# A graph-attention kernel: pairs of turns, then pairs of score tiles, in four of the six heads

## The chip, the core and the metric

The kernel runs on one core of a Trainium2 chip. The core's engines work side by side, each through its own list of instructions in order: TensorE (matmuls, called PE in the profile), VectorE (DVE), ScalarE (ACT), GpSimd (POOL) and SyncE (SP, which issues the DMA transfers). They keep each other in step by semaphores: an instruction raises one when it is done, and another engine waits for its count. The metric is device time of one execution in microseconds (us), lower is better; the time of a kernel is the median of its runs.

## What is computed

Sixteen graphs with 512 nodes and 384 features go through two layers. Each normalises its input, applies a ReLU and adds its result to the input. The first is attention in six heads of 64 under the graph's adjacency mask, the second a graph attention in twelve heads of 32 with a gate. The part that the change touches is the first:

```python
q = _heads(seq_inputs @ Wq + bq)
k = _heads(seq_inputs @ Wk + bk)
v = _heads(seq_inputs @ Wv + bv)
scores = jnp.einsum('bhqd,bhkd->bhqk', q, k) / np.sqrt(HEAD_SIZE)
bias = jnp.where(graph_mask, 0.0, NEG)[:, None]
probs = jax.nn.softmax(scores + bias, axis=-1)
ctx = jnp.einsum('bhqk,bhkd->bhqd', probs, v)
```

## The kernel before

All 16 graphs ("batches") run one after the other in a loop; every engine has its own listing for one batch, written out by hand, and the order in it is the order in which the engine works. Nothing else schedules the work. A graph's 512 nodes are four tiles (or chunks) of 128.

A head of the first layer goes through these steps, each with its engine and line:

- TensorE multiplies queries and keys into a score tile of 128 by 512, two matmuls that add up (`scores`, L1083 and L1084). There are two banks for score tiles, taken in turn.
- VectorE adds the mask, takes the row maximum and leaves the masked scores in one of two buffers (`maxima`, L771). It frees the bank for the tile after the next one.
- ScalarE takes the exponent with the row sum (`exps`, L533).
- VectorE inverts the head's row sums (`inverse`, L776), and GpSimd multiplies the four tiles by them (`normalise`, L356).
- TensorE turns the probabilities chunk by chunk (`turn_probs`, L1094): four transposes of 128 by 128 fill one of two banks, even chunks the first, odd chunks the second. The first chunk waits for GpSimd's four tiles one by one.
- VectorE copies the even chunks out of their bank (`pT_copy`, L786), ScalarE the odd ones (`pT_copy`, L545), which frees the bank for the chunk after the next.
- TensorE multiplies the turned probabilities with the values, two heads at a time (`context`, L1113).

The heads overlap: while head h is turned, the scores of head h + 2 are made, for h = 0 to 3. The score tiles of heads 0 and 1 are made in the batch before, beside its last stage, and heads 4 and 5 are turned beside context products. On TensorE the order of a batch is: heads 0 and 1 with the query product of heads 4 and 5 between them, then their key product, a turn of the mask, the context products of heads 0 and 1, a second turn of the mask, then heads 2 and 3, then heads 4 and 5. The second turn of the mask (L1123) waits until VectorE has split the keys (`qk_low`, L757), since both use the same bank.

VectorE's order in one of the four heads is a copy of chunk 0, in some heads a reciprocal, two maxima, (in head 1 the query split,) a copy of chunk 2 and two maxima. ScalarE's is a copy of chunk 1, two exponents, a copy of chunk 3, two exponents. GpSimd normalises one head after the other; the normalisation of head 1 stands behind the output additions of the batch before (`add_out`, L421 and L423).

The waits of the two functions that change places, each before its first matmul:

```python
pe.wait_ge(smax_ready, START + g * NH0 * TT + n - 1)       # scores: maximum two tiles ago
pe.wait_ge(probs_ready, b * NH0 * TT + h * TT + t + 1)     # turn_probs, chunk 0: normalised
pe.wait_ge(pT_ready[c % 2], START + b * NH0 * 2 + (h * TT + c) // 2)   # turn_probs: bank copied
```

Of the kernel before, what the change touches and what calls it, by code (L numbers as in the profile page):

```python
# [35 lines left out]
TT = N // P  # L36
# [46 lines left out]
def build(nc, x, adj, wq, wk, wv, wf, w1, hw, bc, bf, hb, wsd, ident, pick_in, out):  # L83
    with ExitStack() as ctx:
# [163 lines left out]
        def bank_of(g, *name):  # L248
            return work[place(g, *name)[0]]
# [5 lines left out]
        def drained(eng, g, *name):  # L255

            bank, before, _ = place(g, *name)
            eng.wait_ge(work_drained[bank], START + before + 1)
# [756 lines left out]
        def _(pe):  # L1015
# [45 lines left out]
            def query_key(g, p, name):  # L1061
                by_feature(g, name, "w" + name, p)
# [4 lines left out]
            def scores(g, h, tiles=range(TT)):  # L1067
                s, i = (h // 2) % 2, h % 2
                for t in tiles:
                    n = h * TT + t  # L1070
                    if i == 0 and t == 0:
                        drained(pe, g, "q", h // 2)
                        drained(pe, g, "k", h // 2)
                        pe.wait_ge(k_twice, (g * NPAIR + h // 2 + 1) * 2)
                    if n < 2:

                        if not isinstance(g, int):
                            pe.wait_ge(edge_ready, START + g * STEPS * (HG - 1) - 2 + n)
                    else:

                        pe.wait_ge(smax_ready, START + g * NH0 * TT + n - 1)
                    q = qs[:, s, i, t * P:(t + 1) * P]
                    nc.tensor.matmul(score[n % 2][:], q, kh[:, s, i], start=True, stop=False)  # L1083
                    nc.tensor.matmul(score[n % 2][:], q, kl[:, s, i], start=False, stop=True).then_inc(score_full, 1)  # L1084

            def turn_probs(b, h, c):

                for t in range(TT):
                    if c == 0:
                        pe.wait_ge(probs_ready, b * NH0 * TT + h * TT + t + 1)  # L1090
                    if t == 0:

                        pe.wait_ge(pT_ready[c % 2], START + b * NH0 * 2 + (h * TT + c) // 2)
                    ins = nc.tensor.transpose(turn[c % 2][:, t * P:(t + 1) * P], probs[h % 3][:, t, c * P:(c + 1) * P],  # L1094
                                              ident_f[:])
                ins.then_inc(turn_full, 1)

            def context(b, p, c):

                if p == 0 and c == 0:  # L1100

                    pe.wait_ge(num_drained, START + b * NG)

                    drained(pe, b, "v", TT - 2)
                    drained(pe, b, "v", TT - 1)
                if p == 2 and c == 0:

                    pe.wait_ge(ctx_ready, b * NPAIR + 1)

                pe.wait_ge(pT_ready[c % 2], START + b * NH0 * 2 + (2 * p + 1) * 2 + c // 2 + 1)  # L1110
                for i in range(2):
                    f = (2 * p + i) * DH0
                    ins = nc.tensor.matmul(acc[p % 2][i * DH0:(i + 1) * DH0], v_tok[:, c, f:f + DH0],  # L1113
                                           (pT_late if p == 2 else pT_early)[i][:, c],
                                           start=(c == 0), stop=(c == TT - 1))
                if c == TT - 1:
                    ins.then_inc(ctx_full, 1)

            def turn_adj(b, c):

                work_free(pe, b, "adj", c)
                for t in range(TT):
                    ins = nc.tensor.transpose(bank_of(b, "adj", c)[:, t * P // 2:(t + 1) * P // 2].bitcast(BF16),  # L1123
                                              mask[:, t, c * P:(c + 1) * P], ident_b[:])
                ins.then_inc(work_full, 1)
# [64 lines left out]
            def graph(b, more):  # L1190

                def turn_and_scores(h):
                    for c in range(TT):
                        turn_probs(b, h, c)
                        scores(b, h + 2, (c,))

                turn_and_scores(0)
                query_key(b, 2, "q")
                turn_and_scores(1)
                query_key(b, 2, "k")  # L1200
                turn_adj(b, 0)
                for c in range(TT):
                    context(b, 0, c)
                turn_adj(b, 1)
                turn_and_scores(2)
                turn_and_scores(3)
                for c in range(TT):
                    turn_probs(b, 4, c)
                    context(b, 1, c)
                turn_probs(b, 5, 0)  # L1210
                for c in range(TT):
                    if c + 1 < TT:
                        turn_probs(b, 5, c + 1)
                    context(b, 2, c)

                pe.wait_ge(split, len(names))


                for chunks in ((0, 1), (2,)):
                    if chunks == (2,):  # L1220
                        pe.wait_ge(ctx_ready, (b + 1) * NPAIR)
                    else:
                        pe.wait_ge(ctx_ready, b * NPAIR + 2)
                    for t in (0, 1):
                        by_node(b, "out", ctx_hi, ctx_lo, "wf", t, chunks)
                for t in (2, 3):
                    by_node(b, "out", ctx_hi, ctx_lo, "wf", t)

                turn_norm(b, 1, "norm2", 0)
                turn_norm(b, 1, "norm2", 1)  # L1230
                drained(pe, b, "norm2", 0)
                gate_product(b, 0)
                turn_norm(b, 1, "norm2", 2)
                turn_norm(b, 1, "norm2", 3)

                turn_adj(b, 2)
                turn_adj(b, 3)
                hT_ready(b, "norm2")
                by_feature(b, "feat", "w1", 0)
                by_feature(b, "feat", "w1", 1)  # L1240
                logits(b, 0)
                by_feature(b, "feat", "w1", 2)
                logits(b, 1)
                logits(b, 2)

                drained(pe, b, "feat", 1)
                drained(pe, b, "feat", 2)
                for t in range(TT):
                    turn_feat(b, t)
                gate_product(b, 1)  # L1250

                pe.wait_ge(rows_ready, 2 * b + 1)
                work_free(pe, b, "uq", 0)
                settle(pe)
                for c in range(TT):
                    ins = nc.tensor.transpose(bank_of(b, "uq", 0)[:, c * ROWS:(c + 1) * ROWS],
                                              uq_rows[:, c * P:(c + 1) * P], ident_f[0:ROWS, 0:ROWS])
                ins.then_inc(work_full, 1)
                gate_product(b, 2)

                pe.wait_ge(rlo_ready, b + 1)
                for j in range(HG):
                    spread(b, 0, j)
                gate_product(b, 3)
                if more:
                    turn_norm(b + 1, 0, "norm1", 0)

                for n in range(STEPS):
                    if more and n == STEPS - 1:
                        scores(b + 1, 0, (0, 1))  # L1270
                    aggregate(b, n)
                    if n % TT == TT - 2 and n < STEPS - 2:
                        for j in range(HG):
                            spread(b, n // TT + 1, j)
                    if not more:
                        continue
                    if n in (0, 1, 2):
                        for t in ((1,), (2,), (3,))[n]:
                            turn_norm(b + 1, 0, "norm1", t)
                    if n == 3:  # L1280
                        hT_ready(b + 1, "norm1")
                    if n in (3, 4, 5, 6):
                        query_key(b + 1, (n - 3) // 2, "kq"[n % 2])
                    if n == 7:
                        values(b + 1, 0)

                if more:
                    scores(b + 1, 0, (2,))
                for t in range(TT):
                    turn_sums(b, t)  # L1290
                    if more:
                        scores(b + 1, (t + 3) // TT, ((t + 3) % TT,))
                if more:
                    values(b + 1, 1)
                    values(b + 1, 2)
                    values(b + 1, 3)
                    scores(b + 1, 1, (3,))
# [62 lines left out]
```

## Time and profile before

| | |
|---|---|
| median of three runs | 2081.09 us (2077.71 to 2085.63) |
| span of the profiled execution | 2077.5 us |
| TensorE busy | 1859.4 us, 90% |
| VectorE busy | 1414.8 us, 68% |
| ScalarE busy | 1201.8 us, 58% |
| GpSimd busy | 1098.2 us, 53% |

The profiled execution is listed by its span, from its first to its last instruction; no other time stands beside it. Busy shares are means over stages that are limited by different engines, and TensorE's matmuls overlap in the records, so that its 90% does not say that it is the limit everywhere. What a stage is limited by is seen where an engine stands idle and what ended the wait.

In the rows of the timeline the first number is the start in us from the start of the span, the second the busy time, then engine, line, operation, what is written and read, and how many instructions were merged into the row. A bracket at the end gives the idle time before it, and the engine and line that ended it.

### The profile page before, as it was taken

What the parts mean: (1) busy time and instruction counts of PE and PEld (TensorE: products, weight loads), DVE (VectorE), ACT (ScalarE), POOL (GpSimd) and SP (SyncE); (2) the same over time, 40 slices, a digit from 0 to 9 for tenths busy, and PEclk for the clock granted to TensorE, in tenths of its full rate; (3) what the DMA queues carried; (4) which work ended last, traced back from release to release, by engine and by line L of the source; (5) the groups of instructions that cost most, each with busy time, mean ns of one, the idle gap of its engine ahead of it and who ended that gap; (6) DMA issues with size and microseconds to landing.
All of it is one profiled execution on the core that took longest, in us unless ns stands there. A gap on an engine that the chain in (4) does not pass through costs nothing.

```text
span 2077.5 us, 35937 instructions
## 1 busy us (share of the span) xinstructions
PE 1859.4 (90%) x10608; PEld 1117.5 (54%) x10608; DVE 1414.8 (68%) x3115; ACT 1201.8 (58%) x2311; POOL 1098.2 (53%) x1383
## 2 busy tenths in 40 slices
PE   5998898988999989899999999889898899999986
PEld 4555555555554555546556465555555555455552
DVE  5667576675757667586775857757667575766757
ACT  4566465664656656565564656646566465665654
POOL 3455555464554655445554555555546455465545
PEclk9999999999999999999999999999999999999999
DMA  4001001010000101001010010100101000010000
GB/s 135 1 1 51 0 11 39 0 50 0 20 31 0 50 0 50 0 0 50 0 50 0 4 47 0 50 0 11 39 0 50 0 21 30 0 50 0 31 1 16
DMA packets 38101, 46.29 MB, mean 22 GB/s; under 512 B 2624, under 2 KB 38080, under 8 KB 38080
## 3 DMA queue, kind: packets, MB, share of 16 engines
q1 hardware_dynamic: 38080, 46.03, 6.7%
q8 instruction: 11, 0.18, 0.0%
q14 instruction: 10, 0.08, 0.0%
HBM read 33.44 MB, written 12.58 MB: 22 GB/s over the span
## 4 chain that ended last, share of the span: by engine, by line
PE 42%; issue 21%; POOL 19%; DVE 9%; ACT 7%; DVEq 0%; POOLq 0%; ACTq 0%
PE work L1022 16%; PE acc L1170 7%; PE acc L1174 6%; POOL arena L356 6%; POOL fin_g L421 4%; ACT arena L533 3%; POOL xres L435 3%; PE turn L1094 3%; PE acc L1133 2%; PE score L1083 2%; POOL xres L423 2%; POOL arena L403 2%; POOL arena L412 2%; DVE arena L818 2%; PE score L1084 2%
## 5 line engine op out<-in xcount | busy, mean ns | idle before, releaser
L533 ACT ACTIVATE arena<-sm,nmax 128x512 f32<-128x512 f32 x384 | 275.9, 719 | 142.3 <-DVE nmax L771 140.7
L412 POOL TENSOR_TENSOR arena<-arena,adjT 128x512 f32<-128x512 f32 x192 | 224.0, 1167 | 249.2 <-ACT arena L584 242.4
L356 POOL TENSOR_SCALAR arena<-arena,rinv 128x512 f32<-128x512 f32 x384 | 281.7, 753 | 126.6 <-DVE rinv L776 126.6
L771 DVE CUSTOM_DVE_ANT_0 sm<-score,mask 128x512 f32<-128x512 f32 x384 | 255.0, 680 | 66.3 <-PE score L1084 50.9
L818 DVE SCALAR_TENSOR_TENSOR arena<-score,uqT,adjT 128x512 f32<-128x512 f32 x384 | 269.8, 744 | 16.7 <-PE acc L1174 11.4
L1094 PEld LDWEIGHTS turn<-ident_f,arena 128*128 128x128 f32 x1536 | 180.6, 140 | 137.5 <-issue 78.3
L1094 PE MATMUL turn<-ident_f,arena 128*128 128x128 f32 x1536 | 242.8, 278 | 12.6 <-POOL arena L356 7.7
L1170 PE MATMUL acc<-arena 128*32 128x512 f32 x1536 | 204.5, 604 | 38.7 <-POOL arena L412 28.0
L786 DVE COPY arena<-turn 128x512 f32<-128x512 f32 x192 | 132.4, 689 | 129.2 <-PE turn L1094 128.4
L1083 PE MATMUL score<-kh,qs 128*128 128x512 f32 x384 | 183.6, 478 | 39.3 <-DVE nmax L771 39.2
L1174 PE MATMUL acc<-arena,u_den 128*32 128x512 f32 x1536 | 200.2, 592 | 0.0
L1113 PE MATMUL acc<-arena,v_tok 128*64 128x512 f32 x768 | 193.0, 609 | 5.6 <-DVE arena L786 5.6
L545 ACT ACTIVATE arena<-turn 128x512 f32<-128x512 f32 x192 | 112.8, 587 | 129.9 <-PE turn L1094 127.8
L364 POOL TENSOR_TENSOR rstd<-var,mhalf 128x1 f32<-128x1 f32 x128 | 68.3, 551 | 216.4 <-DVE var L730 216.4
L581 ACT ACTIVATE arena<-turn,nqT 128x512 f32<-128x512 f32 x192 | 131.1, 683 | 66.8 <-PE turn L1154 63.5
L1084 PE MATMUL score<-kl,qs 128*128 128x512 f32 x384 | 151.9, 396 | 0.0
L584 ACT ACTIVATE arena<-arena,uqT 128x512 f32<-128x512 f32 x192 | 138.8, 723 | 6.3
L818 DVE SCALAR_TENSOR_TENSOR arena<-turn,uqT,adjT 128x512 f32<-128x512 f32 x192 | 142.4, 742 | 0.0
L403 POOL TENSOR_TENSOR arena<-arena,uqT 128x384 f32<-128x384 f32 x64 | 60.3, 942 | 147.3 <-DVE uqT L936 147.3
L421 POOL TENSOR_TENSOR fin_g<-arena 128x384 f32<-128x384 f32 x64 | 73.2, 1144 | 120.2 <-DVE arena L848 115.5
L743 DVE SCALAR_TENSOR_TENSOR hT_lo<-work,hT_hi 128x384 fp32r<-128x384 f32 x128 | 70.8, 554 | 81.6 <-ACT hT_hi L501 81.4
L496 ACT ACTIVATE hn<-xres,shift,rstd 128x384 f32<-128x384 f32 x64 | 45.3, 707 | 137.9 <-DVE shift L735 137.9
(138 smaller groups left out, 4100.5 us busy)
## 6 DMA issues: line engine op xcount, KB each, us to landing
x_in<-in_x SPq DMA_DIRECT2D x16, 768.0 KB, 5.8
xres<-in_x SPq DMA_DIRECT2D x16, 768.0 KB, 4.6
out_x<-xres SPq DMA_DIRECT2D x64, 192.0 KB, 1.9
adj_u<-in_adj SPq DMA_DIRECT2D x16, 256.0 KB, 6.0
arena<-in_wq SPq DMA_DIRECT2D x1, 576.0 KB, 6.3
arena<-in_wk SPq DMA_DIRECT2D x1, 576.0 KB, 7.4
arena<-in_wv SPq DMA_DIRECT2D x1, 576.0 KB, 8.5
arena<-in_wf SPq DMA_DIRECT2D x1, 576.0 KB, 9.6
```

The source lines that it names most:

```text
L356: nc.gpsimd.tensor_scalar(pr, pr, rinv[:, h, t:t + 1], 1.0, ALU.mult, ALU.mult).then_inc(probs_ready, 1)
L412: nc.gpsimd.tensor_tensor(edge[:, (n * HG + HG - 1) % 8], t_ring[:, n % 2], adjT[:, n % TT], ALU.mult).then_inc(last_edge_ready, 1)
L533: nc.scalar.activation(probs[h % 3][:, t], sm[:, i % 2], ACT.Exp, scale=-1.0, bias=nmax[:, h, t:t + 1], accum_out=rsum[:, h, t:t + 1]).the ...
L771: nc.vector.tensor_tensor_reduce(sm[:, i % 2], score[i % 2][:], mask[:, t], 1.0, 3.0e38, ALU.add, ALU.min, nmax[:, h, t:t + 1]).then_inc(s ...
L818: nc.vector.scalar_tensor_tensor(out=edge[:, (n * HG + j) % 8], in0=rbank[j][:], scalar=uqT[:, c, q:q + 1], in1=adjT[:, c], op0=ALU.max, o ...
L1022: ins = nc.tensor.matmul(ps, l(c), r(c), start=(c == 0 and i == 0), stop=(c == FC - 1 and i == 2))
L1083: nc.tensor.matmul(score[n % 2][:], q, kh[:, s, i], start=True, stop=False)
L1084: nc.tensor.matmul(score[n % 2][:], q, kl[:, s, i], start=False, stop=True).then_inc(score_full, 1)
L1094: ins = nc.tensor.transpose(turn[c % 2][:, t * P:(t + 1) * P], probs[h % 3][:, t, c * P:(c + 1) * P], ident_f[:])
L1113: ins = nc.tensor.matmul(acc[p % 2][i * DH0:(i + 1) * DH0], v_tok[:, c, f:f + DH0], (pT_late if p == 2 else pT_early)[i][:, c], start=(c = ...
L1170: nc.tensor.matmul(acc[0][j * DH1:(j + 1) * DH1], h_tok[:, c, f:f + DH1], edge[:, (n * HG + j) % 8], start=(c == 0), stop=(c == TT - 1), s ...
L1174: ins = nc.tensor.matmul(acc[1][j * DH1:(j + 1) * DH1], u_den[:, c, g, j], edge[:, (n * HG + j) % 8], start=(n == 0), stop=(n == STEPS - 1 ...
```

## The change

In the four heads whose turns alternate with score tiles, TensorE turned one chunk and made one score tile, four times. Now it turns two chunks, makes two score tiles, and does so twice. The other engines' listings are the same.

```diff
             def graph(b, more):
 
                 def turn_and_scores(h):
-                    for c in range(TT):
-                        turn_probs(b, h, c)
-                        scores(b, h + 2, (c,))
+                    for two in ((0, 1), (2, 3)):
+                        for c in two:
+                            turn_probs(b, h, c)
+                        for c in two:
+                            scores(b, h + 2, (c,))
 
                 turn_and_scores(0)
                 query_key(b, 2, "q")
```

TensorE's listing in the first half of head 2, behind the second turn of the mask (L1123). L1094 is a turn with its four transposes, L1083 and L1084 are the two matmuls of a score tile; the other lines set or check the counts of waits. Before:

```order
L1123 MATMUL work<-ident_b,mask 128x128 x4
L1094 MATMUL turn<-ident_f,arena 128x128 x4
L1074 ISA
L1081 REGISTER_ALU
L1083 MATMUL score<-kh,qs 128x512
L1084 MATMUL score<-kl,qs 128x512
L1094 MATMUL turn<-ident_f,arena 128x128 x4
L1081 REGISTER_ALU
L1083 MATMUL score<-kh,qs 128x512
L1084 MATMUL score<-kl,qs 128x512
```

The same place now:

```order
L1123 MATMUL work<-ident_b,mask 128x128 x4
L1094 MATMUL turn<-ident_f,arena 128x128 x8
L1074 ISA
L1081 REGISTER_ALU
L1083 MATMUL score<-kh,qs 128x512
L1084 MATMUL score<-kl,qs 128x512
L1081 REGISTER_ALU
L1083 MATMUL score<-kh,qs 128x512
L1084 MATMUL score<-kl,qs 128x512
```

The turn of chunk 1 now stands ahead of the first score tile, and both score tiles follow.

TensorE's listing in the second half of head 0, up to the query product (L1022). Before:

```order
L1093 REGISTER_ALU
L1094 MATMUL turn<-ident_f,arena 128x128 x4
L1081 REGISTER_ALU
L1083 MATMUL score<-kh,qs 128x512
L1084 MATMUL score<-kl,qs 128x512
L1094 MATMUL turn<-ident_f,arena 128x128 x4
L1081 REGISTER_ALU
L1083 MATMUL score<-kh,qs 128x512
L1084 MATMUL score<-kl,qs 128x512
L263 ISA
L1022 MATMUL work<-hT_hi,wq_hi 128x512
```

The same place now:

```order
L1093 REGISTER_ALU
L1094 MATMUL turn<-ident_f,arena 128x128 x8
L1081 REGISTER_ALU
L1083 MATMUL score<-kh,qs 128x512
L1084 MATMUL score<-kl,qs 128x512
L1081 REGISTER_ALU
L1083 MATMUL score<-kh,qs 128x512
L1084 MATMUL score<-kl,qs 128x512
L263 ISA
L1022 MATMUL work<-hT_hi,wq_hi 128x512
```

The turn of chunk 3 now stands ahead of the third score tile.

## Rows read from the trace of the kernel before

**Rows 1.** Windows: stretch, length, busy time by engine, granted clock, DMA share, GB/s.

```profile
688.20:816.30 128.10, 116.49 (x665) 69.97 (x664) 87.63 (x194) 74.62 (x145) 68.41 (x87) 0.99 0.06 20
816.30:942.80 126.50, 114.89 (x664) 68.79 (x663) 87.62 (x194) 74.53 (x145) 68.38 (x87) 1.00 0.06 21
...
739.20:742.20 3.00, 1.33 (x10) 0.69 (x9) 2.12 (x5) 1.86 (x4) 2.80 (x4) 1.00 0.00 0
742.20:745.20 3.00, 2.94 (x11) 2.32 (x12) 2.51 (x13) 1.32 (x3) 2.28 (x6) 0.67 0.00 0
```

**Rows 2.** Waits of TensorE: in total, times, longest, in us.

```profile
PE score L1083 <- DVE nmax L771: 39.2, 64, 0.9
```

**Rows 3.** Timeline of TensorE, second half of head 0 and start of head 1.

```profile
945.90 0.50 PE L1083 MATMUL score<-kh,qs 128*128 128x512 f32 x1 [0.66 <-DVE nmax L771]
...
946.47 0.60 PE L1094 MATMUL turn<-ident_f,arena 128*128 128x128 f32 x4
946.82 0.48 PE L1083 MATMUL score<-kh,qs 128*128 128x512 f32 x1
947.14 0.39 PE L1084 MATMUL score<-kl,qs 128*128 128x512 f32 x1
947.37 0.39 PE L1022 MATMUL work<-hT_hi,wq_hi 128*128 128x512 f32 x1
...
950.44 0.33 PE L1094 MATMUL turn<-ident_f,arena 128*128 128x128 f32 x1 [0.34 <-POOL arena L356]
950.53 0.49 PE L1083 MATMUL score<-kh,qs 128*128 128x512 f32 x1
```

**Rows 4.** Timeline of GpSimd: the normalisation of head 1.

```profile
947.67 2.72 POOL L356 TENSOR_SCALAR arena<-arena,rinv 128x512 f32<-128x512 f32 x4
```

**Rows 5.** Timeline of TensorE: head 1's second score tile, and the start of head 2.

```profile
951.75 0.40 PE L1084 MATMUL score<-kl,qs 128*128 128x512 f32 x1
...
960.50 0.40 PE L1123 MATMUL work<-ident_b,mask 128*128 128x128 bf16 x4 [0.62 <-DVE kl L757]
960.73 0.61 PE L1094 MATMUL turn<-ident_f,arena 128*128 128x128 f32 x4
```

**Rows 6.** Timeline of VectorE: maxima of heads 0 to 3 and one reciprocal.

```profile
945.15 0.69 DVE L771 CUSTOM_DVE_ANT_0 sm<-score,mask 128x512 f32<-128x512 f32 x1 [0.17 <-issue]
...
945.76 0.69 DVE L771 CUSTOM_DVE_ANT_0 sm<-score,mask 128x512 f32<-128x512 f32 x1
...
951.50 0.66 DVE L771 CUSTOM_DVE_ANT_0 sm<-score,mask 128x512 f32<-128x512 f32 x1
...
952.37 0.69 DVE L771 CUSTOM_DVE_ANT_0 sm<-score,mask 128x512 f32<-128x512 f32 x1 [0.20 <-PE score L1084]
...
962.93 0.69 DVE L771 CUSTOM_DVE_ANT_0 sm<-score,mask 128x512 f32<-128x512 f32 x1 [0.21 <-PE score L1084]
...
966.43 0.18 DVE L776 RECIPROCAL rinv<-rsum 128x4 f32<-128x4 f32 x1 [0.38 <-ACT arena L533]
966.71 0.69 DVE L771 CUSTOM_DVE_ANT_0 sm<-score,mask 128x512 f32<-128x512 f32 x1
```

**Rows 7.** Timeline of ScalarE, head 2: the second exponent, the second copy, the fourth exponent.

```profile
963.66 0.73 ACT L533 ACTIVATE arena<-sm,nmax 128x512 f32<-128x512 f32 x1
...
964.39 0.58 ACT L545 ACTIVATE arena<-turn 128x512 f32<-128x512 f32 x1
...
965.60 0.71 ACT L533 ACTIVATE arena<-sm,nmax 128x512 f32<-128x512 f32 x1
```

**Rows 8.** Timeline of GpSimd: the normalisation of head 4.

```profile
966.81 2.71 POOL L356 TENSOR_SCALAR arena<-arena,rinv 128x512 f32<-128x512 f32 x4 [3.13 <-DVE rinv L776]
```

**Rows 9.** Timeline of TensorE: the first turns of heads 4 and 5.

```profile
969.57 0.33 PE L1094 MATMUL turn<-ident_f,arena 128*128 128x128 f32 x1 [0.15 <-POOL arena L356]
...
975.63 1.09 PE L1094 MATMUL turn<-ident_f,arena 128*128 128x128 f32 x8
```

**Rows 10.** Windows, as in rows 1: the stretch behind the eight transposes.

```profile
975.80:978.80 3.00, 2.65 (x18) 1.44 (x19) 1.38 (x3) 1.23 (x2) 2.02 (x3) 1.00 0.00 0
```

## The prediction

> **What bounds the kernel now.** I read the windows view first, one stretch for each batch. The loop is periodic: of the fourteen stretches between two batch starts from 178.9 to 1957.3, ten take 126.5 to 127.0 us and four take 127.6 to 128.1 us; one row of each kind stands in [rows 1]. So one batch can be read closely (its first turn starts at 942.83) and its result multiplied by 16. T0 to T3 are the turns of a head, four transposes each, named by their chunk; S0 to S3 are the score tiles beside them, with a first and a second matmul each. Heads are numbered by the turned head.
>
> The waits view gives TensorE 39.2 us of waiting in scores, 64 times (four a batch), for the row maxima on VectorE [rows 2]. The timeline tells where that matters. In head 0, S2 starts at 945.90 after 0.66 us of waiting [rows 3]. But what follows is not bound by TensorE: the last transpose of head 1's T0 starts at 950.44, released by GpSimd, whose four normalising instructions run from 947.67 for 2.72 us [rows 3, 4]. Head 1 is then bound by VectorE: a copy, the maxima at 951.50 and 952.37, the query split, two more maxima and the key split, which releases the mask turn at 960.50 and with it heads 2 and 3 [rows 5, 6]. From head 2 the chain is S1, its maximum, its exponent, ScalarE's copy, two exponents, the reciprocal at 966.43, GpSimd's normalisation from 966.81 for 2.71 us, and head 4's T0, whose last transpose waits for it until 969.57 [rows 6 to 9]. Behind that TensorE runs the context products. So two chains set the length of the four heads, and both begin at the first two score tiles of a head.
>
> **Prices.** From a turn's start to a score is 0.35 us (946.47 to 946.82), from a score's first to its second matmul 0.32 (to 947.14), and 0.23 more until the next thing (947.37), 0.90 in all [rows 3]. Matmuls of two scores in a row keep 0.23 each, so of the 0.90 a score owns 0.46 or 0.47 and a turn 0.43 or 0.44. A maximum starts 0.62 behind the second matmul of its tile (951.75 to 952.37) [rows 5, 6], maxima in a row follow at 0.61 (945.15 to 945.76) [rows 6], and a score may start 0.75 behind the start of the maximum that frees its bank (945.15 to 945.90) [rows 3, 6]. An exponent starts 0.73 behind its maximum (962.93 to 963.66), and what stands behind an exponent on ScalarE 0.73 later (964.39) [rows 6, 7].
>
> **The change part by part.** No instruction is added or removed; VectorE, ScalarE and GpSimd keep their order. On TensorE, S0 goes behind T1 and S2 behind T3, in four heads. The matmuls' own time is unchanged by the prices above. ScalarE's copy of chunk 1 can come earlier, which is worth nothing, since the exponents behind it wait for maxima.
>
> *Head 0.* S2 is still held until 945.90 by the maximum that starts at 945.15. T3 is now ahead of S2 and fills the wait, so S3 starts at 945.76 + 0.75 = 946.51 and TensorE's next stage 0.47 behind that, at 946.98 in place of 947.37: 0.39 us gained [rows 3, 6]. It is hidden by GpSimd: the next turn ends its wait behind 947.67 + 2.72 = 950.39 anyway, and what GpSimd does until 947.67 is the previous batch's output, which waits for no head [rows 4]. If that cover were gone it would be a gain of 0.39.
>
> *Head 1.* T0 ends its wait at 950.44 as before. T1 follows at 950.53 (where S0 starts now), S0 at 950.88, its second matmul at 951.20; the first maximum at 951.82 in place of 951.50 and the second at 951.82 + 0.61 = 952.43 in place of 952.37 [rows 3, 6]. The stop that VectorE had between the two maxima (0.87 from start to start, not 0.61) swallows the rest. On the path: +0.06; bounds 0 and +0.32, the whole lateness of the first maximum. I take 0.06, since it is made of this head's own rows. Queued behind it on VectorE are the query split, two maxima and the key split, for which TensorE waits at 960.50 [rows 5].
>
> *Heads 2 and 3.* T0 starts at 960.73 [rows 5], T1 at 961.16, S0 at 961.51, its second matmul at 961.83, the first maximum at 962.45, its exponent at 963.18, the next exponent at 963.18 + 0.73 = 963.91. Now that second exponent starts at 963.66, because it waits for S1's maximum alone [rows 7]. So ScalarE is 0.25 late from here. In its next three instructions (to 965.60) it never waits, so the reciprocal moves from 966.43 to 966.68, GpSimd from 966.81 to 967.06, and head 4's T0 from 969.57 to 969.82 [rows 6 to 9]. In head 3, T1 gets a new wait: its bank is freed by ScalarE's second copy of head 2, now at 964.39, then at 964.64 [rows 7]. A copy of VectorE or ScalarE is taken to free its bank like a maximum, at most 0.75 behind its start; so T1 starts at 965.39 at the latest, S0, queued behind it, at 965.74, and its maximum could start at 965.74 + 0.32 + 0.62 = 966.68. VectorE comes to that maximum 0.28 behind the reciprocal (966.71 behind 966.43) [rows 6], so at 966.96. The new wait has a cover of 0.28 and costs nothing. On the path: +0.25; bounds 0 and +0.42, by which S0's second matmul, and with it the first maximum, comes later (T1's 0.43 ahead of it).
>
> The sum is 0.06 + 0.25 = **0.31 us a batch, 5.0 us in 16 batches**. All that comes later (contexts, output product, second norm, graph layer) starts from TensorE's context products and moves with them. The bounds are -0.39 and +0.74 a batch, that is -6.2 and +11.8 us. The profiled execution has a span of 2077.5, 0.2 under the fastest of the three runs, 3.6 under their median of 2081.09. The sum is a difference, so I put it on the median: 2081.1 + 5.0 = 2086.1.
>
> **The clock.** Four of the fourteen stretches are some 1.0 to 1.6 us longer (128.10 against 126.50). In such a batch the granted clock is 0.67 in the mean of a 3 us stretch, so the lower of its two levels (1.2 GHz) stood in part of it, behind a stretch in which TensorE was busy for 1.33 of 3.00 us; by its distance to the batch start (54 us) this is the second norm, not the heads [rows 1]. Stages that shift can meet it more or less often; I take the same number, and up to three batches more or fewer for the range (1.6 each, 4.8 us either way).
>
> In head 5, eight transposes run in a row at 975.63, and the granted clock from 975.80 to 978.80 is 1.00, the higher level (2.4 GHz) [rows 9, 10]. The Trainium skill, page "TensorE: Matmul & The Clock Gate", section "Part 4: PE-mode transpose", says that a transpose does not count as TensorE being busy for the clock, which speaks against turns in a row. The trace does not show a fall at the one place where eight stand in a row. What a fall would cost is a rival below.
>
> **The rivals.**
> *Forecast:* head 1 and heads 2 and 3 pay 0.31 a batch, 2086.1. Chance 0.65.
> *Absorbed:* the lateness of the first maximum goes into idle time behind it, and head 0's 0.39 comes out or doesn't: 2081.1 + 16 x (0.31 - 0.39) = 2079.8 to 2081.1. For it: VectorE had such a stop in head 1. Against: ScalarE has none between 963.66 and 965.60 [rows 7]. Chance 0.14.
> *A change from turn to score costs something:* the second matmul of a score follows at 0.32 behind a turn and a matmul otherwise keeps 0.23 [rows 3]. If that 0.09 is lost at each change, two fewer in each of 64 heads give back 11.5 us: 2086.1 - 11.5 = 2074.6. Against: the turn in front is then 0.35 and not 0.44, which takes the 0.09 back, and in most heads TensorE isn't the bound. Chance 0.07, of which 0.02 below 2070.7.
> *Slower, a closed ring in head 3:* T1 waits for ScalarE's copy, that for exponents, those for maxima, those for scores, and S0 is now queued behind T1. It decides once the maximum behind S0 starts later than 966.96, that is once the copy's release comes over 0.28 later than the 0.75 that I allow. Then heads 2 and 3 pay the full 0.42 each, and head 1 its 0.06: 0.90 a batch, 2081.1 + 14.4 = 2095.5. Chance 0.10.
> *Slower, the clock falls in the heads:* one more fall, at the 1.6 us of [rows 1], in each batch gives 2086.1 + 16 x 1.6 = 2111.7. The 1.00 over the eight transposes speaks against it [rows 10]. Chance 0.04.
>
> **How the numbers follow.** Predicted 2086.1. About 0.5% (10.4 us) is what a measurement of this kernel can tell from no change, so faster is under 2070.7 and slower over 2091.5. Faster: 0.02 of the third case and 0.01 for the unnamed, 0.03. Slower: 0.10 and 0.04 of the last two (the forecast would need four more batches with a fallen clock), 0.14. Same: 0.83. The range is 2079.0 to 2093.0: the absorbed case at its lower end, and above it the forecast with three more falls (2090.9) and part of the way to the ring; some 0.08 is left out below and 0.12 above.
>
> **What would show it.** In the profile after: S2 of head 0 still 3.07 behind the batch's first turn, head 1's last transpose of T0 still 7.61 behind it, with 0.39 more idle time ahead of that turn; the mask turn that opens head 2 at 17.73 (now 960.50 - 942.83 = 17.67); head 4's waiting transpose at 27.05 (now 26.74). Batches without a fall at 126.8 to 127.0 would confirm the sum. If they stay at 126.5, the step from the first maximum to the second exponent failed; above 127.3 the ring closed. A granted clock under 1.00 inside the heads would make the sum beside the point.

## The result and the profile after

The changed kernel takes 2086.88 us (median of six runs, 2084.74 to 2089.58), the kernel before 2079.71 us (six runs on the same chip). The ratio of after to before is 1.0036 with a 95% interval of 1.0021 to 1.0051: the change makes the kernel slower by about a third of a percent, 4.4 to 10.6 us.

In the waits view of before (total, times, longest in us), beside the scores of [rows 2], the turns stand with

```profile
PE turn L1094 <- POOL arena L356: 7.7, 29, 0.3
```

In the same view of after, scores wait less and turns more:

```profile
PE score L1083 <- DVE nmax L771: 21.5, 33, 0.9
PE turn L1094 <- POOL arena L356: 14.1, 48, 0.3
...
PE turn L1094 <- ACT arena L545: 2.6, 15, 0.2
```

TensorE lost 17.7 us of waiting in scores (39.2 to 21.5), and yet the kernel is longer: here the engine's total of waits said nothing of the path. The last line is new, the turn of chunk 1 in head 3 that now waits for ScalarE's copy, 0.17 us in 15 batches.

The windows of three batches after (stretch, length, busy time by engine, granted clock, DMA share, GB/s), to be read beside [rows 1]:

```profile
434.60:561.40 126.80, 115.65 (x664) 68.69 (x663) 87.55 (x194) 74.35 (x145) 68.23 (x87) 1.00 0.06 21
...
816.80:944.10 127.30, 117.09 (x665) 70.23 (x664) 87.65 (x194) 74.53 (x145) 68.25 (x87) 0.99 0.06 21
944.10:1072.60 128.50, 117.33 (x665) 69.90 (x664) 87.59 (x194) 74.42 (x145) 68.27 (x87) 0.99 0.06 20
```

The shortest batches went from 126.5 to 126.8 or 126.9 us. Five of the fourteen stretches take 128.4 or 128.5 us (four were long before), and the rest lie between.

One batch of after in TensorE's timeline (start, busy time, engine, line, operation; its first turn starts at 944.08, so 944.08 is to be taken off for a comparison with 942.83 taken off the rows of before):

```profile
944.08 1.04 PE L1094 MATMUL turn<-ident_f,arena 128*128 128x128 f32 x8
...
947.15 0.50 PE L1083 MATMUL score<-kh,qs 128*128 128x512 f32 x1
...
947.76 0.50 PE L1083 MATMUL score<-kh,qs 128*128 128x512 f32 x1
...
948.33 0.39 PE L1022 MATMUL work<-hT_hi,wq_hi 128*128 128x512 f32 x1
...
951.02 0.33 PE L1094 MATMUL turn<-ident_f,arena 128*128 128x128 f32 x1 [0.21 <-POOL arena L356]
951.69 0.77 PE L1094 MATMUL turn<-ident_f,arena 128*128 128x128 f32 x5 [0.34 <-POOL arena L356]
952.21 0.48 PE L1083 MATMUL score<-kh,qs 128*128 128x512 f32 x1
...
961.88 0.40 PE L1123 MATMUL work<-ident_b,mask 128*128 128x128 bf16 x4 [0.72 <-DVE kl L757]
962.11 1.04 PE L1094 MATMUL turn<-ident_f,arena 128*128 128x128 f32 x8
...
963.93 1.03 PE L1094 MATMUL turn<-ident_f,arena 128*128 128x128 f32 x8
...
966.64 0.66 PE L1094 MATMUL turn<-ident_f,arena 128*128 128x128 f32 x4 [0.17 <-ACT arena L545]
967.05 0.48 PE L1083 MATMUL score<-kh,qs 128*128 128x512 f32 x1
967.36 0.39 PE L1084 MATMUL score<-kl,qs 128*128 128x512 f32 x1
...
971.16 0.33 PE L1094 MATMUL turn<-ident_f,arena 128*128 128x128 f32 x1 [0.33 <-POOL arena L356]
```

Behind the first turn, S2 of head 0 starts at 3.07 as before [rows 3]; the query product starts at 4.25 (4.54 before); head 1's first turn still ends its wait for GpSimd at 7.61; the mask turn stands at 17.80 (17.67 before, [rows 5]) and head 4's waiting transpose at 27.08 (26.74 before, [rows 9]).

The links of heads 1 and 2 in the timelines of VectorE, ScalarE and GpSimd after, to be read beside [rows 6 to 8]:

```profile
953.13 0.69 DVE L771 CUSTOM_DVE_ANT_0 sm<-score,mask 128x512 f32<-128x512 f32 x1 [0.30 <-PE score L1084]
...
953.75 0.69 DVE L771 CUSTOM_DVE_ANT_0 sm<-score,mask 128x512 f32<-128x512 f32 x1
...
960.30 1.52 DVE L757 SCALAR_TENSOR_TENSOR kl<-work,bias_c,kh 64x512 fp32r<-64x512 f32 x2 [2.24 <-ACT kh L512]
...
963.84 0.69 DVE L771 CUSTOM_DVE_ANT_0 sm<-score,mask 128x512 f32<-128x512 f32 x1 [0.40 <-PE score L1084]
...
968.03 0.18 DVE L776 RECIPROCAL rinv<-rsum 128x4 f32<-128x4 f32 x1 [0.46 <-ACT arena L533]
968.31 0.69 DVE L771 CUSTOM_DVE_ANT_0 sm<-score,mask 128x512 f32<-128x512 f32 x1
```

```profile
957.48 0.73 ACT L533 ACTIVATE arena<-sm,nmax 128x512 f32<-128x512 f32 x1 [1.61 <-DVE nmax L771]
...
964.58 0.73 ACT L533 ACTIVATE arena<-sm,nmax 128x512 f32<-128x512 f32 x1 [0.79 <-DVE nmax L771]
...
965.30 0.71 ACT L533 ACTIVATE arena<-sm,nmax 128x512 f32<-128x512 f32 x1
...
966.01 0.57 ACT L545 ACTIVATE arena<-turn 128x512 f32<-128x512 f32 x1
...
967.19 0.72 ACT L533 ACTIVATE arena<-sm,nmax 128x512 f32<-128x512 f32 x1
```

```profile
968.41 2.69 POOL L356 TENSOR_SCALAR arena<-arena,rinv 128x512 f32<-128x512 f32 x4 [3.38 <-DVE rinv L776]
```

Before, VectorE waited for the second score tile in both heads (the bracket at 952.37 and at 962.93 in [rows 6]). Now it waits for the first one, and the second maximum follows without a wait, 0.61 or 0.62 later. In head 2, the second exponent (965.30, without a wait behind the first) and all that hangs on it come later by this. In head 1, the way from the maxima to the mask turn leads over ScalarE too: the key split at 960.30 waits 2.24 us for ScalarE's copy of the keys, which stands behind two exponents, and the first of these waits for the third maximum (957.48).

### The profile page after: what moved, and what is told of

Read it like the earlier page. It is cut to its first block, busy times and chain, and to the rows that moved or that the text cites. A ratio compares the mean times of both kernels' runs of the same rounds, so it can differ in the third digit from the quotient of the medians.

```text
span 2086.7 us, 35937 instructions
## 1 busy us (share of the span) xinstructions
PE 1877.7 (90%) x10608; PEld 1121.8 (54%) x10608; DVE 1414.4 (68%) x3115; ACT 1199.0 (57%) x2311; POOL 1095.4 (52%) x1383
## 4 chain that ended last, share of the span: by engine, by line
PE 42%; issue 21%; POOL 19%; DVE 9%; ACT 7%; DVEq 0%; POOLq 0%; ACTq 0%
PE work L1022 16%; PE acc L1170 7%; PE acc L1174 6%; POOL arena L356 6%; POOL fin_g L421 3%; ACT arena L533 3%; POOL xres L435 3%; PE turn L1094 3%; PE score L1083 2%; PE acc L1133 2%; PE score L1084 2%; POOL xres L423 2%; POOL arena L403 2%; POOL arena L412 2%; DVE arena L818 2%
## 5 line engine op out<-in xcount | busy, mean ns | idle before, releaser
L1094 PE MATMUL turn<-ident_f,arena 128*128 128x128 f32 x1536 | 234.1, 282 | 22.5 <-POOL arena L356 14.1
L1094 PEld LDWEIGHTS turn<-ident_f,arena 128*128 128x128 f32 x1536 | 170.8, 141 | 144.4 <-issue 78.6
L1083 PE MATMUL score<-kh,qs 128*128 128x512 f32 x384 | 177.5, 462 | 21.5 <-DVE nmax L771 21.5
L1084 PE MATMUL score<-kl,qs 128*128 128x512 f32 x384 | 152.2, 396 | 0.0
```

## The experiments

Two theories were set against each other. A: the score tile that stands behind two turns makes the first maximum late, and in head 2 that passes through the first exponent to the second, and on to GpSimd and head 4. B: the loss comes from the new wait of head 3's turn for ScalarE's copy (the ring of the prediction). C, to compare with, is that all pairs pay alike. Besides, two things had to be shown: that GpSimd hides the gain of head 0, and what the granted clock has to do with the rest. The marks in the first three columns are read from the timelines, in us behind the first turn of a batch, as medians over fifteen batches, good to 0.01; "shortest batch" is the least distance between two batch starts. Each ratio is to runs of the kernel before on the same chip, whose median was 2079.71 for the change, 2082.77 for the next four kernels and 2082.28 for the last four. Pairs in head 1 alone were not run; what head 1 pays is read from the mask turn.

| kernel | query product | mask turn | first context product of head 4 | shortest batch | median | ratio to before, 95% interval |
|---|---|---|---|---|---|---|
| before | 4.54 | 17.67 | 27.00 | 126.55 | | |
| the change | 4.25 | 17.78 | 27.32 | 126.85 | 2086.88 | 1.0021 to 1.0051 |
| first pairs only | 4.54 | 17.81 | 27.36 | 126.90 | 2087.54 | 1.0016 to 1.0045 |
| second pairs only | 4.24 | 17.65 | 27.10 | 126.66 | 2081.44 | 0.9993 to 1.0023 |
| pairs in head 2 | 4.54 | 17.64 | 27.18 | 126.80 | 2084.94 | 1.0003 to 1.0033 |
| pairs in head 3 | 4.54 | 17.64 | 26.96 | 126.50 | 2080.23 | 0.9974 to 1.0012 |
| pairs in head 0 | 4.25 | 17.68 | 27.01 | 126.53 | 2081.52 | 0.9988 to 1.0023 |
| GpSimd's order | 4.54 | 16.96 | 26.29 | 125.87 | 2067.45 | 0.9919 to 0.9965 |
| GpSimd's order, pairs in head 0 | 4.25 | 16.67 | 26.00 | 125.56 | 2067.79 | 0.9918 to 0.9961 |
| GpSimd's order, the change | 4.25 | 16.81 | 26.35 | 125.93 | 2068.75 | 0.9926 to 0.9961 |

**First pairs only.**

```diff
-                    for c in range(TT):
+                    for c in (0, 1):
+                        turn_probs(b, h, c)
+                    for c in (0, 1):
+                        scores(b, h + 2, (c,))
+                    for c in (2, 3):
                         turn_probs(b, h, c)
                         scores(b, h + 2, (c,))
```

> Only the first pair of each of the four heads is made (T0 T1 S0 S1, then T2 S2 T3 S3). Theory A (S0's lateness reaches the second exponent of head 2 through the first exponent): the whole loss is in the first pair, head 4's waiting transpose stands 27.05 us behind the batch's first turn, as in the change (26.74 before, 27.06 in the profile of the change), the time is about that of the change, some 5 us over before. Rival B (the ring: turns of head 3 that wait for ScalarE's copy): the same within 0.1, since T1 of head 3 still waits. Rival C (both pairs pay alike): 26.90.

Head 4's waiting transpose stands at 27.10 (27.06 in the change), and the time, 2087.54, is that of the change within noise. The first pairs alone give the whole loss. This does not yet tell A from B.

**Second pairs only.**

```diff
-                    for c in range(TT):
+                    for c in (0, 1):
                         turn_probs(b, h, c)
                         scores(b, h + 2, (c,))
+                    for c in (2, 3):
+                        turn_probs(b, h, c)
+                    for c in (2, 3):
+                        scores(b, h + 2, (c,))
```

> Only the second pair of each of the four heads is made (T0 S0 T1 S1, then T2 T3 S2 S3). Theory A: S2 of head 2 comes 0.43 later, its maximum 0.11 later than now (it was held by the copy before it), the third exponent 0.12 later: head 4's waiting transpose at 26.86, the time some 2 us over before; head 0's second pair gains 0.39 of TensorE's time that is lost in the wait for GpSimd in head 1. Rival B: 26.74, since no first pair stands in head 3. Rival C: 26.90.

The waiting transpose stands at 26.84 (26.86 by A), 0.10 later than before; fourteen of the fifteen batches lie between 26.82 and 26.86 and one at 26.90. B's 26.74 is out, and C's 26.90 is what one batch shows and the median does not. So second pairs alone cost something at head 4, but beside the first pairs they add nothing. The time cannot tell this kernel from before.

**Pairs in one head.** The change's loop stands for one value of h alone, the old loop for the other three.

> Pairs in head 2 alone, the other three heads as before. Theory A: the mask turn that opens head 2 stays at 17.67 behind the batch's first turn, head 4's waiting transpose moves from 26.74 to 26.99 (0.25 us a batch, 4 us in all). Rival B (the ring in head 3): T1 of head 3 stands behind S0 again, so nothing is lost but what head 2 itself gives: 26.74. Rival C: a quarter of the whole, 26.82.

> Pairs in head 3 alone. Theory A: nothing on the path, because the reciprocal that releases the normalisation of head 4 follows the exponents of head 2's scores: head 4's waiting transpose at 26.74, the time that of before. Rival B (the ring): T1 of head 3 waits for ScalarE's copy and S0 behind it; the loss of heads 2 and 3 is here, 26.99. Rival C: 26.82.

Head 2 alone makes the first context product of head 4 0.18 later; head 3 alone costs nothing (26.96, and 126.50). So the loss of the second half is in head 2, as A says. Counted from the mask turn, head 2 alone loses 0.21 (27.18 - 17.64 = 9.54 against 27.00 - 17.67 = 9.33), which is what the change itself shows between mask turn and head 4 (27.08 - 17.80 = 9.28 against 26.74 - 17.67 = 9.07), and less than the 0.25 expected. Its shortest batch, 0.25 longer, says less, since in every batch of that execution the granted clock fell. The ring did not close.

**Pairs in head 0.**

> Pairs in head 0 alone. Theory: TensorE reaches the query product 0.39 us earlier in each batch, and all of it is lost in the wait of head 1's first turn for GpSimd's normalisation: that turn's last transpose stays at 7.61 behind the batch's first turn, the mask turn at 17.67, the time that of before within noise. Rival (the gain is real but eaten elsewhere): the last transpose comes at 7.22 and the loss shows later.

The timeline of TensorE in that kernel, one batch, from its first turn (937.43) on:

```profile
937.43 1.03 PE L1094 MATMUL turn<-ident_f,arena 128*128 128x128 f32 x8
...
941.67 0.39 PE L1022 MATMUL work<-hT_hi,wq_hi 128*128 128x512 f32 x1
...
943.78 0.38 PE L1094 MATMUL turn<-ident_f,arena 128*128 128x128 f32 x2
944.37 0.33 PE L1094 MATMUL turn<-ident_f,arena 128*128 128x128 f32 x1 [0.21 <-POOL arena L356]
945.04 0.33 PE L1094 MATMUL turn<-ident_f,arena 128*128 128x128 f32 x1 [0.34 <-POOL arena L356]
```

The query product starts 4.24 behind the first turn, not 4.54, and the last transpose still at 7.61: TensorE comes early and waits for GpSimd's tiles one by one. The gain is there, 0.30 (0.29 between the medians) and not the 0.39 of the expectation, and it is lost here.

**GpSimd's order.** GpSimd normalises head 1 of the next batch ahead of its last output addition.

```diff
             def graph(b, more):
 
-                normalise(b, 1)
                 normalise(b, 2)
...
                 add_out(b, 2)
+                if more:
+                    normalise(b + 1, 1)
                 add_out(b, 3)
...
             normalise(0, 0)
+            normalise(0, 1)
             with pool.Fori(0, B - 1) as b:
```

> The change is left out; instead GpSimd normalises head 1 ahead of its last output addition (add_out of tile 3), not behind it. If GpSimd's order is the cover that hides head 0's gain, head 1's first turn starts as soon as the query product ends, 6.65 behind the batch's first turn, without a wait; head 1's chain on VectorE moves with it, and the mask turn that opens head 2 goes from 17.67 to 16.99: 0.68 us a batch less, some 2069 us. If something else holds head 1 as well (the copy of chunk 1 on ScalarE, the gate's buffer that the last addition frees), it stays at 17.3 or more.

Two views of that kernel's timeline, TensorE and GpSimd (lines of TensorE are two higher here, since two were added above it):

```profile
943.03 0.40 PE L1024 MATMUL work<-hT_hi,wq_lo 128*128 128x512 f32 x1
943.26 0.60 PE L1096 MATMUL turn<-ident_f,arena 128*128 128x128 f32 x4
943.62 0.48 PE L1085 MATMUL score<-kh,qs 128*128 128x512 f32 x1
```

```profile
939.21 2.72 POOL L356 TENSOR_SCALAR arena<-arena,rinv 128x512 f32<-128x512 f32 x4
941.88 1.04 POOL L421 TENSOR_TENSOR fin_g<-arena 128x384 f32<-128x384 f32 x1
```

GpSimd is done with head 1 at about 941.9, the turn follows the query product at 943.26 without a wait, and the mask turn goes from 17.67 to 16.96 (16.99 expected). GpSimd's place in line was the cover, worth 0.68 us in the shortest batch (126.55 to 125.87), and 0.35% to 0.81% of the whole.

> GpSimd's order as in the last kernel, and pairs in head 0 alone. If GpSimd was the cover, head 0's 0.39 us now comes out: head 1's first turn starts at 6.26 behind the batch's first turn, the mask turn at 16.60, 1.07 us a batch less than before, some 2063 us. If the pairs bring nothing of their own: as the kernel without pairs.

With the cover gone, head 0's pairs come out: 16.67 against 16.96, and 125.56 against 125.87. That is about the 0.29 that head 0 alone showed. But the median is the same as without pairs. In this kernel eight of the fourteen batches were long, in the other five. Its windows, a short and a long batch, and two stretches of each, 49.9 to 56.3 us behind the batch start:

```profile
178.70:304.30 125.60, 114.95 (x664) 68.80 (x663) 87.61 (x194) 74.52 (x145) 68.41 (x87) 1.00 0.06 21
304.30:431.10 126.80, 116.18 (x664) 69.89 (x663) 87.60 (x194) 74.45 (x145) 68.33 (x87) 0.99 0.06 21
```

```profile
228.60:231.80 3.20, 1.49 (x10) 0.85 (x10) 2.32 (x5) 1.89 (x4) 3.00 (x4) 1.00 0.00 0
231.80:235.00 3.20, 3.17 (x16) 2.53 (x17) 2.51 (x13) 1.69 (x4) 2.48 (x6) 1.00 0.00 0
354.20:357.40 3.20, 1.50 (x11) 0.85 (x12) 2.32 (x5) 1.91 (x4) 3.00 (x4) 0.97 0.00 0
357.40:360.60 3.20, 3.20 (x11) 2.60 (x12) 2.48 (x13) 1.28 (x3) 2.48 (x6) 0.50 0.00 0
```

Both batches do the same thing: in the first stretch TensorE is busy for 1.5 of 3.2 us, with transposes between short waits, in the second it starts the feature products. In the long batch the granted clock of the second stretch is 0.50, the lower level, and 11 matmuls run where 16 do in the other. TensorE's timeline of the long batch at that place:

```profile
354.20 0.54 PE L1039 MATMUL work<-ident_f,hn 128*128 128x128 f32 x3 [0.21 <-DVE hT_lo L745]
355.67 0.55 PE L1039 MATMUL work<-ident_f,hn 128*128 128x128 f32 x3 [0.92 <-ACT hn L498]
356.63 0.40 PE L1125 MATMUL work<-ident_b,mask 128*128 128x128 bf16 x4 [0.42 <-DVE hT_lo L745]
357.39 0.61 PE L1125 MATMUL work<-ident_b,mask 128*128 128x128 bf16 x4 [0.36 <-DVE hT_lo L745]
357.81 0.77 PE L1024 MATMUL work<-hT_hi,w_hi 128*128 128x512 f32 x1
358.37 0.63 PE L1024 MATMUL work<-hT_lo,w_hi 128*128 128x512 f32 x1
```

Turns of the second norm and of the mask stand between waits of 0.21 to 0.92 us, and the products behind them are 0.56 us apart at first (357.81 to 358.37).

The lower level does not make every batch long. In the change, the batch of 127.30 us shown above has 0.99 as well; there the level stood over the products of the gate (49.2 us behind the batch start), behind which TensorE has waits for other engines left:

```profile
866.00:869.20 3.20, 3.20 (x11) 3.11 (x12) 1.57 (x5) 1.58 (x3) 3.04 (x4) 0.51 0.00 0
```

> GpSimd's order as in the last two kernels, and the whole change. Head 0 gives 0.39 and the wait 0.68, head 1 takes back 0.06, heads 2 and 3 take back 0.25: 0.76 us a batch less than before, some 2068 us, and head 4's waiting transpose comes at 25.98 behind the batch's first turn (26.74 before, 27.06 in the change).

The mask turn at 16.81 and the first context product at 26.35 fit the sum to 0.01 once the measured 0.29 of head 0, 0.11 of head 1 and 0.21 of head 2 stand in place of 0.39, 0.06 and 0.25. This kernel is still faster than before, and slower than GpSimd's order with pairs in head 0 alone by 0.35 at head 4.

**The clock taken out.** To show whether little work in that stage makes the batches long, thirteen matmuls a batch, whose result nobody reads, are put into TensorE's waits of the second norm.

```diff
+            def fill(n):
+                for _ in range(n):
+                    nc.tensor.matmul(turn[0][:, 0:D], w_hi["wq"][:, 0, 0:P], w_hi["wq"][:, 0, :],
+                                     start=True, stop=True)
...
+                fill(2)
                 turn_norm(b, 1, "norm2", 0)
+                fill(2)
                 turn_norm(b, 1, "norm2", 1)
+                fill(2)
                 drained(pe, b, "norm2", 0)
                 gate_product(b, 0)
                 turn_norm(b, 1, "norm2", 2)
+                fill(4)
                 turn_norm(b, 1, "norm2", 3)
 
+                fill(2)
                 turn_adj(b, 2)
+                fill(1)
                 turn_adj(b, 3)
```

> The kernel before with thirteen extra matmuls a batch on TensorE, whose result nobody reads, put into its short waits of the second norm. Theory: in that stage the granted clock falls in some batches because TensorE does little there; with the waits filled no batch is over 127 us, all batches take the 126.55 us that the best take now, and the time is that of before less the excess of its batches (6.7 us over fourteen), some 2073 us. Rival (the long batches have another cause, or the extra matmuls delay the norm): long batches stay, the time is 2080 us or more.

> The changed kernel with the same thirteen extra matmuls. Theory: all batches take 126.87 us; without fallen clocks the change costs 0.32 us in each of 16 batches and nothing else, so the time is 5.1 us over that of f_before, some 2078 us. Rival (the rest of the 7.2 us that the medians differ by is something that the change does outside the four heads): the difference to f_before stays at 7 us.

> GpSimd's order moved and pairs in head 0 alone, as in e_gp_head0, with the same thirteen extra matmuls. Theory: e_gp_head0 was no faster than e_gp because eight of its fourteen batches had a fallen clock (1.1 to 1.3 us each) where e_gp had five; filled, every batch takes 125.6 us and the time is some 2058 us. Rival: the gain of head 0 was lost elsewhere and the time stays at 2067.

One batch of each in the windows view, in this order:

```profile
936.87:1063.39 126.52, 117.27 (x677) 70.76 (x676) 87.57 (x194) 74.60 (x145) 68.40 (x87) 1.00 0.06 21
```

```profile
938.05:1064.97 126.92, 118.07 (x677) 70.69 (x676) 87.55 (x194) 74.41 (x145) 68.27 (x87) 1.00 0.06 21
```

```profile
930.33:1055.90 125.57, 117.26 (x677) 70.73 (x676) 87.56 (x194) 74.44 (x145) 68.23 (x87) 1.00 0.06 21
```

| kernel with the extra matmuls | fourteen batches, shortest to longest | median | runs | ratio to before, 95% interval |
|---|---|---|---|---|
| before | 126.52 to 126.62 | 2071.29 | 2070.77 to 2072.24 | 0.9938 to 0.9970 |
| the change | 126.88 to 126.94 | 2076.86 | 2075.99 to 2078.16 | 0.9970 to 0.9996 |
| GpSimd's order, pairs in head 0 | 125.54 to 125.60 | 2055.92 | 2055.47 to 2057.05 | 0.9862 to 0.9900 |

No batch is long any more, in any of the three, and the runs lie within 2.2 us. The shortest batches stay where they were without the extra matmuls (126.55, 126.85 and 125.56), so that these cost nothing of their own. With that the change costs 2076.86 - 2071.29 = 5.57 us; by the batches it is (1776.8 - 1772.0) / 14 = 0.34 us each. The third kernel is the fastest of all, some 25 us (1.2%) faster than the kernel before. GpSimd's order with the extra matmuls but without pairs was not run, so that head 0's part in this is known from the marks and the shortest batches alone.

## Why the prediction was right

The prediction was 2086.1 us, with 5.0 us of loss; the median is 2086.88, and the loss is 5.57 us with the clock's falls taken out, 7.2 us between the medians with them. The mechanism was right; that the figures lie so close is in part luck. The median of before, on which the sum was put, was 1.4 us lower over six runs than over the first three, the falls added some 2 us, and the terms of heads 1 and 2 were wrong by +0.05 and -0.04, which cancel.

- *Head 0: no effect, hidden by GpSimd.* Right, and shown twice: with pairs in head 0 alone nothing moved behind the wait, and with GpSimd's order changed the gain came out. Its size was wrong, 0.29 for 0.39. I let TensorE's next stage follow 0.47 behind the start of S3, the price of a score behind another. S3 starts at 947.76 (3.68, as forecast), 0.75 behind the maximum that frees its bank, so behind a wait, and the next stage 0.57 later, at 948.33. That a score behind a wait keeps 0.57 stood in [rows 3] (945.90 to 946.47).
- *Head 1: +0.06.* The mechanism was right: the first maximum is late and the stop ahead of the second one swallows most of it. It measured +0.11 (17.78 against 17.67). From head 1's last waiting transpose to S0 I took 0.09 + 0.35 = 0.44; it is 0.52 (951.69 to 952.21). By the prediction's own price a turn put in front moves a score by 0.43 or 0.44, as I charged in head 2, and 0.09 + 0.43 is the 0.52. The path was told too short as well: the last leg to the mask turn leads over ScalarE's exponents and its copy of the keys, for which the key split waits, and it handed the lateness on.
- *Heads 2 and 3: +0.25.* Right in its links: from T0 of head 2, the first maximum was to start at 1.72, the two exponents at 2.45 and 3.18; they start at 1.73, 2.47 and 3.19 (963.84, 964.58 and 965.30, less 962.11, and the same from 960.73 in the prediction). The second exponent is 0.26 late, but the copy behind it only 0.24 (3.90 against 3.66), the fourth exponent 0.21 (5.08 against 4.87), the reciprocal 0.22 (5.92 against 5.70) and head 4's transpose 0.21: ScalarE's steps were a little shorter than before (0.71 and not 0.73 from the second exponent to the copy), which the prediction took as unchanged. Where the loss was placed was right too: first pairs carry it, head 3 alone costs nothing. Between the mask turn and head 4 it is 0.21, with the change and with pairs in head 2 alone.
- *The cover in head 3.* T1 waits for ScalarE's copy and starts 4.53 behind head 2's first turn; 4.66 was allowed. S0's second matmul starts at 967.36 in the same timeline, so its maximum could have started at about 967.98; VectorE came to it at 968.31. The cover was 0.33, 0.28 by the prediction.
- *No saving from fewer changes between turn and score.* In head 2 eight transposes and two score tiles take 963.93 - 962.11 = 1.82 us to the next turn, twice the 0.90 of one turn and one score [rows 3].
- *The clock in the heads.* The sentence of the Trainium skill that speaks against turns in a row (page "TensorE: Matmul & The Clock Gate", section "Part 4: PE-mode transpose") brought no loss here: without the falls of the second norm, the changed kernel's batches all have the same length within 0.06 us, and their granted clock is 1.00. The stretch ahead of the fall shown above does consist of transposes and waits, which agrees with it, but the same stretch stood in the short batch beside it without a fall. So no run here tells what the transposes do from what the waits do.
- *The clock in the second norm.* I took the same number of long batches; there were four before and five after. The lower level stood in more than these: the granted clock of a whole batch is 0.99 and not 1.00 in nine of the fourteen before and in twelve after. What it costs depends on what it falls on: over the gate's products little, over the feature products more than 1 us. In the profiled executions the fourteen batches are 1778.4 us before and 1785.5 us after, 6.4 and 8.7 us over the same batches with the extra matmuls (1772.0 and 1776.8). So 2.3 of the 7.1 us there go with the falls. Why the changed kernel meets them more often is not shown; the excess differs from run to run.

## What to carry to other kernels

Follow an instruction that is moved to the first engine that waits for the *earlier* of two results: two results that come out as a pair make the second no earlier and the first late, and an in-order queue behind (here ScalarE's exponents) hands the lateness to the second. Before removing a wait, look at what the engine waits for next; here another engine's place in line hid the whole gain, and moving that one step was worth more than the change. Where runs scatter by more than the effect, compare marks within a batch and its shortest batches, and find out what makes the long ones.

## What was not expected of the hardware

TensorE's clock fell behind a stretch that had only short waits: the longest single one ahead of the fall shown above was 0.92 us, with the engine busy for 1.50 of 3.20 us. The feature products behind it ran at 0.50 of the full clock, and batches in which that happened were 1.1 to 1.6 us longer; a fall over the gate's products cost at most some 0.4 us (126.9 to 127.3 in the change). Matmuls without any use in those waits took 9.6 us off the kernel before (2080.89 to 2071.29 on the same chip, 0.9938 to 0.9970). They also made runs repeat: 2070.77 to 2072.24 with them, 2073.5 to 2085.77 without.
